# Storing output images whole, and 24 unread products on TensorE ahead of the first convolution

### What is the reference?

```python
def _gn(v, G=32, eps=1e-5):
    ...
    return ((g - m) / jnp.sqrt(s + eps)).reshape(v.shape)

def _L0_conv_ref(x, weight, gamma, beta, bn_mean, bn_var):
    residual = x
    out = binary_activation(x)                 # forward value: sign(x)
    out = binary_conv3x3(out, weight, stride=1)  # forward weights: mean|w| * sign(w), per output channel
    out = batchnorm_inference(out, gamma, beta, bn_mean, bn_var)
    return out + residual

x = x + _L0_conv_ref(_gn(x), ...)
```

### What was edited?

Every pair but the last is stored with one transfer for each image, after both groups are finished; the last pair is still stored by groups. The loop of SyncE starts at -1, so that the loads of pairs n+6 and n+7 follow the stores of pairs n and n+1 (before, the loads of n+5 and n+6 followed the first group of n+1). A load waits for one store of its image's buffer instead of two. TensorE multiplies weights by weights 24 times, with 512 columns each, into the banks of `conv` between the small product of pair 0 and the first convolution; the first product of the convolution overwrites them.

```diff
             def load(n, h):
                 b = n % NB
                 if n >= NB:
-                    sp.wait_ge(stored[b][h], 16 * G * (n // NB))
+                    sp.wait_ge(stored[b][h], 16 * (n // NB))
...
-            def store_first(n, g):
+
+            def store_first(n):
+                sp.wait_ge(top_done, G * (n + 1))
+                sp.dma_start(out_v[2 * n], xt[n % NB][:, 0, :]).then_inc(stored[n % NB][0], 16)
+
+            def store_second(n):
+                sp.wait_ge(bot_done, G * (n + 1))
+                sp.dma_start(out_v[2 * n + 1], xt[n % NB][:, 1, :]).then_inc(stored[n % NB][1], 16)
+
+            def store_group(n, g):
                 lo, hi = GR[g][0] * CHUNK, GR[g][1] * CHUNK
                 sp.wait_ge(top_done, G * n + g + 1)
                 sp.dma_start(out_v[2 * n, :, lo:hi], xt[n % NB][:, 0, lo:hi]).then_inc(stored[n % NB][0], 16)
-
-            def store_second(n, g):
-                lo, hi = GR[g][0] * CHUNK, GR[g][1] * CHUNK
                 sp.wait_ge(bot_done, G * n + g + 1)
                 sp.dma_start(out_v[2 * n + 1, :, lo:hi], xt[n % NB][:, 1, lo:hi]).then_inc(stored[n % NB][1], 16)
...
-            for n in range(0, P + 2, 2):
+            for n in range(-1, P - 1, 2):
                 for m in (n, n + 1):
-                    if there(m - 1):
-                        store_first(m - 1, 1)
-                        store_second(m - 1, 1)
-                    if there(m):
-                        store_first(m, 0)
-                        store_second(m, 0)
-                for m in (n + NB - 1, n + NB):
+                    if 0 <= m < P - 1:
+                        store_first(m)
+                        store_second(m)
+                for m in (n + NB, n + NB + 1):
                     if NB <= m < P:
                         load(m, 0)
                         load(m, 1)
+            for g in range(G):
+                store_group(P - 1, g)
...
+            def warm_up(count):
+
+                for i in range(count):
+                    pe.matmul(conv[:, i % CHUNKS, 0:4 * O], wT[:, 0, :], wT[:, 0:4, :].rearrange("c t o -> c (t o)"),
+                              start=True, stop=True)
+
             for n in range(-1, P + 1):
                 if n == 0:
                     pe.wait_ge(w_ready, 1)
+                    warm_up(24)
                 if there(n):
                     sums(n, 0)
```

More of the change, by code:

```diff
@@ L194, in _ @@
                         load(m, 1)
+            for g in range(G):
+                store_group(P - 1, g)
             for b in range(NB):
                 for h in range(2):
-                    sp.wait_ge(stored[b][h], 16 * G * ((P - 1 - b) // NB + 1))
+                    uses = (P - 1 - b) // NB + 1
+                    sp.wait_ge(stored[b][h], 16 * (uses + (G - 1 if b == (P - 1) % NB else 0)))
         @block.gpsimd
```

### What did one profiled run look like?

The page is one execution under the profiler, slowest core; times in us unless marked ns, Lnnn a source line. Parts: engine busy times, 40 slices in busy tenths (PEclk is TensorE's granted clock), DMA queues, the critical chain, the costliest instruction groups (busy, mean ns, idle before and its releaser), DMA issues.

```text
span 527.2 us, 6683 instructions
## 1 busy us (share of the span) xinstructions
PE 482.8 (92%) x2313; PEld 405.3 (77%) x2313; DVE 479.1 (91%) x533; ACT 460.9 (87%) x260; POOL 357.9 (68%) x338
## 2 busy tenths in 40 slices
PE   0089999999999999999999998999999999998993
PEld 0078888888888787878878787887878788787882
DVE  1678999999999999999999998999999998998765
ACT  5899999999998989899898998989899998988620
POOL 1158767777788666668866667876666787666790
PEclk9999999999999999999999999999999999999998
DMA  8999996999999999999999999999999999996556
GB/s 299 426 426 422 369 392 256 398 396 424 424 422 405 422 430 416 426 404 426 422 420 430 406 427 412 413 407 422 426 411 428 406 427 419 418 402 259 244 225 263
DMA packets 28400, 206.54 MB, mean 392 GB/s; under 512 B 3664, under 2 KB 3664, under 8 KB 20176
## 3 DMA queue, kind: packets, MB, share of 16 engines
q1 hardware_dynamic: 27792, 206.12, 95.1%
q10 hardware_dynamic: 576, 0.00, 0.1%
HBM read 103.35 MB, written 102.76 MB: 391 GB/s over the span
## 4 chain that ended last, share of the span: by engine, by line
DVE 38%; DMA 34%; PE 12%; issue 7%; SPq 3%; ACT 3%; POOL 2%; DVEq 1%; ACTq 0%
DMA xt<-in_x_dram 34%; DVE tuples L431 12%; DVE xt L469 11%; PE conv L358 11%; DVE pk L453 7%; DVE xt L461 6%; SPq L166 2%; PE conv L367 1%; ACT s L302 1%; POOL xt L249 1%; SPq L176 1%; DVEq L67 1%; ACT bot L311 1%; ACT junk L290 1%; ACT junk L295 1%
## 5 line engine op out<-in xcount | busy, mean ns | idle before, releaser
L358 PE MATMUL conv<-pk,wT 128*128 128x448 f32 x2016 | 456.5, 380 | 17.3 <-DVE pk L453 9.1
L358 PEld LDWEIGHTS conv<-pk,wT 128*128 128x128 f32 x2016 | 377.6, 189 | 67.7 <-issue 21.8
L249 POOL TENSOR_SCALAR xt<-xt,xscale,xbias 128x1568 f32<-128x1568 f32 x128 | 213.5, 1683 | 121.8 <-DVE pk L453 118.4
L302 ACT ACTIVATE s<-xt,group 128x3136 fp8e4<-128x3136 f32 x64 | 182.8, 2905 | 5.6 <-DVE group L446 5.1
L431 DVE BATCH_NORM_STATS2 tuples<-xt 128x6 f32<-128x448 f32 x224 | 120.2, 609 | 16.7 <-DMA xt<-in_x_dram 16.7
L461 DVE SCALAR_TENSOR_TENSOR xt<-conv,oscale,xt 128x1792 f32<-128x1792 f32 x64 | 116.4, 1819 | 10.3 <-PE conv L367 10.1
L469 DVE SCALAR_TENSOR_TENSOR xt<-bot,oscale,xt 128x1792 f32<-128x1792 f16 x64 | 120.8, 1887 | 0.0
L453 DVE SCALAR_TENSOR_TENSOR pk<-s 128x1568 fp32r<-128x1568 fp8e4 x64 | 114.2, 1786 | 2.1 <-ACT s L302 2.1
L311 ACT ACTIVATE bot<-conv 128x1792 f16<-128x1792 f32 x64 | 93.8, 1466 | 24.1 <-PE conv L358 24.0
L290 ACT ACTIVATE junk<-xt 128x3136 fp8e4<-128x3136 f32 x32 | 90.3, 2821 | 23.2 <-DMA xt<-in_x_dram 21.7
L295 ACT ACTIVATE junk<-xt,chan 128x3136 fp8e4<-128x3136 f32 x32 | 93.0, 2905 | 0.0
(11 more groups left out here) (38 smaller groups left out, 38.3 us busy)
## 6 DMA issues: line engine op xcount, KB each, us to landing
xt<-in_x_dram SPq DMA_DIRECT2D x64, 1568.0 KB, 17.1
out_dram<-xt SPq DMA_DIRECT2D x64, 896.0 KB, 10.5
out_dram<-xt SPq DMA_DIRECT2D x64, 672.0 KB, 11.9
xt<-in_L_conv_weight_dram SPq DMA_DIRECT2D x1, 576.0 KB, 4.8
bn<-in_L_conv_gamma_dram ACTq DMA_DIRECT2D x1, 0.5 KB, 5.0
bn<-in_L_conv_beta_dram ACTq DMA_DIRECT2D x1, 0.5 KB, 9.0
bn<-in_L_conv_bn_mean_dram ACTq DMA_DIRECT2D x1, 0.5 KB, 12.3
bn<-in_L_conv_bn_var_dram ACTq DMA_DIRECT2D x1, 0.5 KB, 15.7
```

The costliest lines, as they stand in the source:

```text
L249: pool.tensor_scalar(part, part, xscale[:, h:h + 1], xbias[:, h:h + 1], ALU.mult, ALU.add)\
L302: act.activation(s[:, h, :, :].rearrange("c h w -> c (h w)"), xt[n % NB][:, h, :], ACT.Sign, saturate=False, scale=-1.0, bias=group[n % 2] ...
L358: last = pe.matmul(conv[:, c, 0:CHUNK], wT[:, t, :], pk[n % 2][:, c * ROWS + ky:(c + 1) * ROWS + ky, kx:kx + W], start=(t == 0), stop=(t = ...
```

### How long did it take before?

| | before |
|---|---|
| median of 3 runs | 528.69 us |
| profiled execution, its own time | 529.01 us |
| its span in the trace | 527.2 us |
| TensorE matmul busy | 482.8 us (92%) |
| VectorE busy | 479.1 us (91%) |
| ScalarE busy | 460.9 us (87%) |
| GpSimd busy | 357.9 us (68%) |
| DMA, bytes and mean rate | 206.54 MB, 392 GB/s |
| queue of SyncE, share of 16 DMA engines | 95.1% |
| stores | 64 of 896 KB, 64 of 672 KB |
| loads of x | 64 of 1568 KB |

### What was predicted before the run?

The prediction took TensorE to bound the start and the DMA queue to starve a nearly full TensorE in the middle: 528.7 - 1.7 (warm start) - 3.0 (faster transfers) = 524.0 us, between 518.5 and 529.0 us.

### What happened to the run time?

Faster: a run takes 1.8% less time than it did.

The kernel after the change takes 519.1 us (median of 4 runs, 519.04 to 519.54) against 528.74 us before (528.31 to 529.19); the ratio is 0.9819, with a 95% interval of 0.9802 to 0.9836. That is 9.6 us faster, where 4.7 us were forecast.

The account below looks back on a forecast made before the run.

Parts of the forecast that it names:

- the queue limits the middle: From 200 to 480 us: TensorE's 7.5 us of idle time are waits on the DMA, whose share is about 1.00.
- the order of stores and loads: Before 85 us: the first store starts later, at about 55 us, and the queue idles a few microseconds more.
- Faster transfers: Whole-image stores at the rate of loads: 103 MB in 243 instead of 254 us, up to 11 us; some 3 us kept.
- the ceiling: TensorE's idle time from 200 to 480 us, 7.5 us, of which the prediction kept some 3 us as gain.
- The 1.7 us from the start: First convolution: 24 products fill TensorE's idle 9 us, so its first nine products take 2.0 instead of 3.70 us.
- The way to slower: Late, bulkier stores delay every second pair's loads, half a microsecond in each of 15 rounds: about 534 us; slower had chance 0.14.

### Why the prediction had the right side and half of the size

**The main cause.** The point at which the loads enter the one queue of loads and stores made the kernel faster, by 9.8 us with nothing else changed. In the kernel before, SyncE issued the four loads of a round behind the stores of the first group of a pair that wasn't done yet. That kept 1.8 MB of stores ahead of the loads in a queue that is full from 100 us on, and let the queue run partly empty before that (DMA share 0.88 from 60 to 100 us). The change ends a round at a whole pair, so the first of the four loads goes out 6.2 us earlier, and all go ahead of those stores. With the products, all stores and rows as before, and only the loads at the new point, the kernel took 518.3 us against 528.0 us for the products alone: 9.8 us. With the new place but the old moment of issue it took 523.2 us (give or take 1.6 us). So place and moment are worth about half each, 4.8 and 4.9 us.

**Where the time is won.** In the traces the last load lands at 476.1 us before and at 466.2 us after the change, and the end comes 51.1 us behind it in both. With the products alone it lands at 473.9 us, with the loads moved as well at 465.5 us. An estimate from the packet records of these two traces shares out the 8.4 us: 1.4 MB less stood ahead of the last load (3.4 us), 0.9 MB more was moved by 100 us (2.2 us), and from there on the full queue moved 422 instead of 419 GB/s (2.9 us). The same estimate for the place alone gives 4.1 us for fewer bytes and 2.9 us for a faster queue, less 2.5 us because the run holds its stores back and moves 1.0 MB less by 100 us. So that 4.8 us lies near the 4.3 us that 1.8 MB take at 424 GB/s is partly luck. Why the order makes a full queue faster stays open. The gain comes once and not in each round: a pair moves 6.42 MB, which TensorE's pace of 14.86 us a pair asks for at 432 GB/s, and no run had more than 428 GB/s from 200 to 400 us.

One edit at a time, the times go: before 528.4 us; with the 24 products 528.0; with the loads moved as well 518.3; with both groups of a pair stored late, in two transfers for each image, 521.9; with these joined to one, which is the change, 519.1.

**The forecast that the queue limits the middle: right.** It took the 7.5 us of TensorE's idle time between 200 and 480 us for waits on the DMA. Half of the chain of waits from 200 to 300 us was loads, and with the products and only the loads moved no idle time was left from 60 to 400 us.

**The step that failed: the order of stores and loads was only counted as a cost.** The prediction said that the first store starts later and that the queue idles a few microseconds more before 85 us, and took this off the gain. It is a cost: from 50 to 85 us the DMA share fell from 0.90 to 0.75, which is 5 us of the queue, and storing a pair late, with rows still short, took the kernel from 518.3 to 521.9 us, 3.6 us. That is also why the change moves no more than the kernel before from 60 to 100 us, 341 GB/s in both, where the loads moved without late stores gave 374 GB/s. But the same edit moved the loads, and this term, worth 9.8 us, the prediction left at nothing: it didn't ask what stood ahead of a load in the queue. The issue times and the 17.1 us from issue to landing were there to be read.

**Faster transfers: the term was met, the ceiling was too low.** It reckoned up to 11 us of DMA time from longer rows and kept 3 us. With everything else of the change in place, cutting each whole-image store in two by columns cost 2.8 us, so the 3 us were met, but as part of another sum; this holds the length of the rows and the number of transfers together. The ceiling of 7.5 us, TensorE's idle time from 200 to 480 us, was too low. From 165.6 to 490.3 us, 21 pairs took 324.7 us, 12.6 us more than at the undisturbed pace of 14.86 us a pair; after the change the excess is 3.1 us. The idle time of the busiest engine understated that: over these 21 pairs it was 9.5 us before, of which 2.0 us lay outside the stretch that the prediction looked at, and the other 3.1 us of the excess are time in which the trace counts TensorE as busy.

**The 1.7 us from the start: nearly there at its place (1.5 us), lost behind it.** The 24 products were forecast to take 8.0 us and took 8.23, and the first nine of the convolution fell from 3.70 to 2.17 us. One pair later the lead is 0.5 us (45.94 against 46.42 us). ScalarE had to finish the signs of the next pair first, its copy of the sums began at 37.78 instead of 38.23 us, and TensorE waited 1.24 us for it. The products are worth 0.4 us beside the new stores (519.5 against 519.1 us); alone their ratio was 0.999, with an interval that includes 1. Before the change the first nine products took 0.41 us each after 9 us of idleness and the next ones 0.22 us, while the granted clock of this profile reads 1.00 of 2.4 GHz. The Trainium skill, "TensorE: Matmul & The Clock Gate", Part 1, says that the array's default is a throttled clock that activity releases. The two rates are of that kind, but the granted clock doesn't agree, so no run here shows that it was the clock.

**The way to slower (534 us, bulkier stores holding up the loads): not what the change did.** It was seen elsewhere: with the loads left at their old point and every second pair stored whole, the kernel took 532.3 us. In the change the loads moved too.

**The sum.** 528.7 - 1.7 - 3.0 = 524.0 us was forecast. The parts measured are -0.4 for the products, -9.8 for the loads, +3.6 for the late stores and -2.8 for joining them: -9.4 us, where the change and the kernel before, timed side by side, differ by 9.6 us.

### What carries over to other kernels?

Where one queue carries loads and stores and is always full, ask for each load how many bytes stand ahead of it that nobody needs soon, and what the issuing engine waits for just before it. Here, putting the loads ahead of half a pair of stores was worth 9.8 us of 528 us, with not a byte less moved; fewer transfers with longer rows brought 2.8 us beside it, and with the loads at their old place, for every second pair, none: that kernel was 4.3 us slower. A lead won at the start must be followed to the next engine in line before it is counted.

### What was not expected of the hardware?

A store over 64 of the 128 channels is much slower than one over all: with each whole-image store cut into two by channels, rows still 12.5 KB, the kernel took 539.5 us instead of 519.1, and stores alone moved 214 GB/s at a DMA share of 0.82, that is 261 GB/s at full share, against 406 GB/s over 128 channels. A row took 868 to 880 ns at the median instead of 474 ns. Mixed with loads, from 200 to 400 us, the queue still moved 417 GB/s, against 427 GB/s in the change. The Trainium skill, "DMA: Bandwidth & Descriptors", Rules for kernel authors, advises one transfer over all 128 partitions instead of two over halves, since both halves use the same engines. The trace agrees with the advice, and the cost here, 20.4 us, is more than an absence of gain.

A fuller queue isn't always an equally fast one. From 200 to 400 us the share was 1.01 in every run, but the rate went from 413 to 428 GB/s. By the packet records of the trace, a row of 5376 bytes takes 206 ns at the median, one of 7168 bytes 272 ns and one of 12544 bytes 469 ns, so cutting a row in two costs 9 ns. Summed over all 16 engines, that is 4.5 us for 7936 rows. The remainder of the 11.2 us by which the packets' summed time fell (from 501.5 to 490.3 us, the small packets aside) lies mainly in packets that take longer than the median: between 200 and 400 us those of 12544 bytes took 487 ns on average before, when only loads had them, and 471 ns after, when loads and stores did. In the kernel before, from 228 to 232 us, packets of loads took 494, 510, 555 and 693 ns on average in the four microseconds, and in the last of them the rate fell to 293 GB/s. There a round's last loads meet the next stores; what slows these packets wasn't settled.
